# A first 3x3 convolution on TensorE: one f32 product per tap column, or three f16 products of high and low halves

## What was changed

The 3x3 convolution runs in f16. ScalarE scales the pixels by the factor that normalises them and centres them in place (`scale_x`), and copies them to f16 in a second instruction (`high_x`); GpSimd subtracts that copy from the f32 pixels to give the low halves (`low_x`), four times for each unit, after bands 1, 3, 5 and 7. The taps are split in two as well (`copy_wrow`), and high and low tap lie beside each other in one 32-bit word, so that a band is still one GpSimd multiplication of as many 32-bit elements by a 0/1 mask. TensorE makes nine f16 products for each sample in place of three f32 ones; a weight operand is every second f16 of the band. The odd quads' results are evacuated by ScalarE (four activations each), the even ones' by VectorE. The f32 pixels have two buffers in place of four, free once `low_x` has read them, and SyncE issues the loads of a unit in other places of its program. The means, factors and hidden vectors of a group come from tables that the first block stores to DRAM and `load_tables` reads back. The first block gets a few small instructions for these tables and for a bound of the weights.

```diff
@@ -77,6 +77,11 @@
 SX = 2.0 ** 8
+W0_MAX = 2.0 ** 14
+TABLES = 3
+XT = 2
 SW = 2.0 ** 16
...
@@ -211,7 +234,14 @@
         link(dve.tensor_tensor(s["hm"][:], s["rs"][:], s["t1"][:], ALU.mult))
         link(dve.tensor_copy(s["rs"][:], s["hm"][:]))
         dve.tensor_tensor(s["pooled"][:], s["dev"][:], s["rs"][:], ALU.mult).then_inc(to_psum, 1)
+        link(dve.tensor_tensor(s["t2"][:], s["vare"][:], s["rs"][:], ALU.mult))
+        link(dve.tensor_reduce(most["sd"][:], s["t2"][:], AX.X, ALU.max))
+        dve.tensor_tensor(most["sum"][:], most["sd"][:], most["up"][:], ALU.add).then_inc(to_psum, 1)
+        dve.tensor_scalar(tables[:, 0, :], s["rs"][:], SX, None, ALU.mult)
+        link(dve.tensor_tensor(s["t1"][:], s["gmean"][:], s["rs"][:], ALU.mult))
+        dve.tensor_scalar(tables[:, 1, :], s["t1"][:], -SX, None, ALU.mult)
+        dve.tensor_copy(tables[:, 2, :], s["gmean"][:]).then_inc(tables_ready, 1)
         dve.wait_ge(consts_loaded, 16 * 12)
         dve.tensor_scalar(col["rve"][:], bnvec[:, 3:4], EPS, None, ALU.add).then_inc(to_act, 1)
         dve.wait_ge(act_done, 2)
@@ -225,21 +255,28 @@
         dve.wait_ge(psum_ready, 3)
         dve.tensor_scalar(s["hlin"][:], ps[0:C, 4 * B:5 * B], bnvec[:, 2:3], col["bnscale"][:, 0:1],
                           ALU.subtract, ALU.mult).then_inc(to_act, 1)
+        dve.wait_ge(psum_ready, 4)
+        link(dve.tensor_copy(limit["bound"][:], pbound[:, 0:1]))
+        fog = first_of_group[:].unsqueeze(2).broadcast_to([C, G, B])
+        dve.tensor_tensor(wide[:], fog, s["t2"][:].unsqueeze(1).broadcast_to([C, G, B]), ALU.mult).then_inc(to_psum, 1)
+        link(dve.tensor_scalar(t["unscale"][:], limit["bound"][:], 1.0 / (SX * W0_MAX), None, ALU.mult))
+        link(dve.reciprocal(limit["r"][:], limit["bound"][:]))
+        for _ in range(2):
+            link(dve.tensor_tensor(limit["t"][:], limit["r"][:], limit["bound"][:], ALU.mult))
+            link(dve.tensor_scalar(limit["t"][:], limit["t"][:], -1.0, 2.0, ALU.mult, ALU.add))
+            link(dve.tensor_tensor(limit["r"][:], limit["r"][:], limit["t"][:], ALU.mult))
+        link(dve.tensor_scalar(limit["r"][:], limit["r"][:], W0_MAX, None, ALU.mult))
+        link(dve.tensor_tensor(most["identity"][:], bnvec[:, 6:7], limit["r"][0:C, :], ALU.mult))
         dve.wait_ge(act_done, 3)
         link(dve.tensor_scalar(s["hm"][:], s["hsig"][:], bnvec[:, 4:5], bnvec[:, 5:6], ALU.mult, ALU.add))
-        fog = first_of_group[:].unsqueeze(2).broadcast_to([C, G, B])
-        dve.tensor_tensor(wide[:], fog, s["gmean"][:].unsqueeze(1).broadcast_to([C, G, B]), ALU.mult).then_inc(to_psum, 1)
-        dve.wait_ge(psum_ready, 4)
+        link(dve.tensor_scalar(s["hm"][:], s["hm"][:], limit["r"][0:C, 0:1], None, ALU.mult))
+        dve.wait_ge(psum_ready, 5)
         pw = pwide[:].rearrange("p a n -> p (a n)")
-        link(dve.tensor_scalar(t["negmean"][:], pw, -1.0, None, ALU.mult))
-        dve.tensor_tensor(wide[:], fog, s["rs"][:].unsqueeze(1).broadcast_to([C, G, B]), ALU.mult).then_inc(to_psum, 1)
-        dve.wait_ge(psum_ready, 5)
-        link(dve.tensor_tensor(t["hidden"][:], pw[0:C, :].rearrange("p (g b) -> p g b", b=B),
-                               s["hm"][:].unsqueeze(1).broadcast_to([C, G, B]), ALU.mult))
-        hid = t["hidden"][:].rearrange("p g b -> p (g b)")
-        link(dve.tensor_scalar(hid, hid, bnvec[:, 6:7], None, ALU.add))
+        dve.scalar_tensor_tensor(hidden[:], pw[0:C, :].rearrange("p (g b) -> p g b", b=B), most["identity"][:, 0:1],
+                                 s["hm"][:].unsqueeze(1).broadcast_to([C, G, B]), ALU.mult, ALU.add).then_inc(tables_ready, 1)
     @block.scalar
     def _(act):
...
@@ -339,10 +377,17 @@
     def sb(name, shape, dt=F32):
         return ctx.enter_context(nc.sbuf_tensor(name, shape, dt))
-    xt = [sb(f"xt{k}", [H, XB, W]) for k in range(XCHUNKS)]
-    band0 = [sb(f"band0_{i}", [H, QB * K0, W0]) for i in range(2)]
+    xt = [sb(f"xt{i}", [H, XB, W]) for i in range(XT)]
+    x_hi = [sb(f"x_hi{k}", [H, XB, W], F16) for k in range(XCHUNKS)]
+    x_lo = [sb(f"x_lo{k}", [H, XB, W], F16) for k in range(XCHUNKS)]
+    band0 = [sb(f"band0_{i}", [H, QB * K0, W0, 2], F16) for i in range(2)]
     wmix = sb("wmix", [C, B * K0 * K0])
-    wrow = [sb(f"wrow{i}", [H, B * K0 * K0]) for i in range(2)]
+    wrow = [sb(f"wrow{i}", [H, B * K0 * K0, 2], F16) for i in range(2)]
+    HI, LO = 1, 0
+    table = [sb(f"table{i}", [H, TABLES, B]) for i in range(2)]
+    hidden = [sb(f"hidden{i}", [C, B]) for i in range(2)]
+    w2 = [sb(f"w2_{i}", [C, GC * K0 * K0]) for i in range(2)]
+    level = [sb(f"level{i}", [H, B]) for i in range(2)]
     x1row = [sb(f"x1row{i}", [H, B, W]) for i in range(2)]
     strip = [sb(f"strip{j}", [H, SR, W]) for j in range(LOOP)]
     norm = [sb(f"norm{i}", [H, FILL, TR, TCOL]) for i in range(2)]
...
@@ -464,9 +516,21 @@
     def _(sp):
         def load(v, k):
-            need(sp, conv0_quad, QUADS * (v.u - 1) + XB // QB * (k + 1))
+            need(sp, x_low, XCHUNKS * v.u + k + 1 - XT)
             src = d["x_rows"][bass.ds(v.u, 1), :, XB * k:XB * (k + 1), :]
-            sp.dma_start(xt[k][:], src.rearrange("a h b w -> h (a b) w")).then_inc(x_loaded[k], 16)
+            sp.dma_start(xt[k % XT][:], src.rearrange("a h b w -> h (a b) w")).then_inc(x_loaded[k % XT], 16)
+        def load_tables(v):
+            need(sp, evac0_even, QUADS // 2 * GC * (v.group - 1))
+            need(sp, evac0_odd, QUADS // 2 * GC * (v.group - 1))
+            row = d["tables"][bass.ds(GC * v.group, 1), :]
+            sp.dma_start(table[v.gslot][:].rearrange("p i b -> p (i b)"),
+                         bass.AP(row.tensor, row.offset, [[0, H], [1, TABLES * B]],
+                                 runtime_checks=row.runtime_checks)).then_inc(table_in[v.gslot], 16)
+            sp.dma_start(w2[v.gslot][:], d["w2rot"][:, bass.ds(GC * K0 * K0 * v.group, GC * K0 * K0)]
+                         ).then_inc(hidden_in[v.gslot], 16)
+            sp.dma_start(hidden[v.gslot][:], d["hidden"][bass.ds(v.group, 1), :, :].rearrange("a c b -> (a c) b")
+                         ).then_inc(hidden_in[v.gslot], 16)
         def store(v):
             need(sp, evac1_done, BANKS * (v.u + 1))
@@ -501,9 +565,13 @@
         def step(turn, j):
             a, n, o = Unit(turn, j), Unit(turn, j + 1), Unit(turn, j + 6)
-            b = Unit(turn, j - 1)
+            b, w = Unit(turn, j - 1), Unit(turn, j + 5)
+            if o.real and o.c == 0:
+                load_tables(o)
             if n.real:
                 load_taps(n)
+            if w.real:
+                load(w, 3)
             if a.real:
                 halo_copies(a, 2)
                 halo_copies(a, 3)
@@ -511,15 +579,14 @@
                 store(b)
             if o.real:
                 load(o, 0)
-                load(o, 1)
             if n.real:
                 halo_copies(n, 0)
             if o.real:
-                load(o, 2)
+                load(o, 1)
             if n.real:
                 halo_copies(n, 1)
             if o.real:
-                load(o, 3)
+                load(o, 2)
         units(sp, step)
         store(Unit(TURNS - 1, LOOP - 1))
@@ -529,12 +596,32 @@
     @block.scalar
     def _(act):
-        def centre(v, k):
-            need(act, x_loaded[k], 16 * (v.u + 1))
-            for b in range(XB):
-                ins = nc.scalar.activation(xt[k][:, b, :], xt[k][:, b, :], ACT.Identity,
-                                           bias=t["negmean"][:, bass.ds(B * v.group + XB * k + b, 1)])
-            ins.then_inc(centred, 1)
+        def scale_x(v, k):
+            need(act, x_loaded[k % XT], 16 * (XCHUNKS // XT * v.u + k // XT + 1))
+            need(act, table_in[v.gslot], 16 * (v.turn + 1))
+            x = xt[k % XT]
+            for i in range(XB):
+                b = XB * k + i
+                ins = nc.scalar.activation(x[:, i, :], x[:, i, :], ACT.Identity, bias=table[v.gslot][:, 1, b:b + 1],
+                                           scale=table[v.gslot][:, 0, b:b + 1])
+            ins.then_inc(scaled, 1)
+        def high_x(v, k):
+            need(act, scaled, XCHUNKS * v.u + k + 1)
+            need(act, conv0_quad, QUADS * (v.u - 1) + XB // QB * (k + 1))
+            nc.scalar.activation(x_hi[k][:], xt[k % XT][:], ACT.Copy).then_inc(x_high, 1)
+        def evac0(v, q):
+            need(act, conv0_quad, QUADS * v.u + q + 1)
+            if q == 1:
+                need(act, level_set, v.u + 1)
+                need(act, stripped, XCHUNKS * (v.u - 1))
+            for i in range(QB):
+                b = QB * q + i
+                ins = nc.scalar.activation(x1row[v.slot][:, b, :], p0[q % 2][:, i, :], ACT.Identity,
+                                           bias=level[v.slot][:, b:b + 1], scale=t["unscale"][:, 0:1])
+            ins.then_inc(evac0_odd, 1)
         def root(v):
             need(act, vare_ready, v.group + 1)
@@ -568,24 +655,37 @@
             if a.real:
```

(118 more changed lines are left out.)

18 lines of the change are left out of this document (13 added, 5 removed).

## What the kernel has to compute

```python
def _gn(v, G=32, eps=1e-5):
    B_, C_, H_, W_ = v.shape
    g = v.reshape(B_, G, C_ // G, H_, W_)
    m = jnp.mean(g, axis=(2, 3, 4), keepdims=True)
    s = jnp.var(g, axis=(2, 3, 4), keepdims=True)
    return ((g - m) / jnp.sqrt(s + eps)).reshape(v.shape)
...
# layer 0: a 3x3 depthwise convolution whose weights depend on the sample
pooled = jnp.mean(gn_x, axis=(2, 3))
h1 = (pooled @ w1.T - running_mean) * jax.lax.rsqrt(running_var + BN_EPS) * gamma + beta
wdyn = (jax.nn.sigmoid(h1) @ w2.T + b2).reshape(B, 96, 3, 3)
x = x + depthwise(gn_x, wdyn) + bias[None, :, None, None]
# layer 1: a fixed 9x9 depthwise convolution, one kernel for each channel
x = x + depthwise(_gn(x), diffusion_kernel(diff_metric))
```

## The kernel as it stood

| what | value |
|---|---|
| median of 3 runs | 4560.57 us (4559.28 to 4564.36) |
| the profiled execution, its time and its span | 4557.05 us, 4555.3 us |
| granted TensorE clock, mean | 0.992 |
| busy: PE, DVE, POOL, ACT | 85%, 76%, 56%, 41% of the span |
| `conv0` matmuls (L780), f32, 18432 records | 2248.9 us busy |
| `band` (L611), POOL, 768 instructions | 2461.1 us busy, mean 3206 ns |
| `centre` (L535), ACT, 3072 instructions | 937.2 us busy, mean 391 ns |
| `evac0` (L641), DVE, 768 instructions | 565.9 us busy, mean 737 ns |
| the chain that ended last, PE L780 and PE L822 (`conv1`) | 40% and 24% of the span |
| the chain that ended last, SPq and DMA | 8% and 3% of the span |

### Profiler output for the unedited kernel

One profiled execution on the slowest core, in us unless ns is written; L12 is line 12 of the kernel. 1 busy time (PEld: TensorE's weight loads), 2 busy tenths in 40 slices (PEclk: granted clock), 3 DMA queues, 4 the chain that ended last, 5 costly groups with the idle time before them and its releaser, 6 DMA issues.

```text
span 4555.3 us, 119878 instructions
## 1 busy us (share of the span) xinstructions
PE 3886.2 (85%) x42978; PEld 3716.9 (82%) x42978; DVE 3443.2 (76%) x4865; ACT 1879.6 (41%) x4652; POOL 2539.8 (56%) x919
## 2 busy tenths in 40 slices
PE   0000489999999999999999999999999999999986
PEld 0000389999999999999999999999999999999985
DVE  8999677777777777777777777777777777777773
ACT  0000144544444454444444444444444444444432
POOL 1000386666666666666666666666666666666640
PEclk9999999999999999999999999999999999999998
DMA  9999336766666666666776666666766667666766
GB/s 398 428 428 428 139 90 143 167 159 162 152 162 157 159 154 162 161 160 152 165 165 157 161 154 166 158 158 151 165 158 158 153 164 165 157 162 152 163 144 155
DMA packets 667137, 830.25 MB, mean 182 GB/s; under 512 B 75600, under 2 KB 641584, under 8 KB 641872
## 3 DMA queue, kind: packets, MB, share of 16 engines
q1 hardware_dynamic: 666224, 820.69, 68.4%
q10 hardware_dynamic: 224, 0.70, 0.0%
HBM read 430.40 MB, written 202.03 MB: 139 GB/s over the span
## 4 chain that ended last, share of the span: by engine, by line
PE 72%; SPq 8%; DMA 3%; issue 3%; DVE 1%; ACT 1%; DVEq 0%; ACTq 0%
PE p L780 40%; PE p L822 24%; PE pt L790 6%; SPq L483 4%; DMA halo_top<-tile_lo 2%; DMA xt<-in_x_dram 2%; SPq L498 1%; PE pw L770 1%; SPq L475 1%; SPq L495 1%; ACT xt L535 0%; ACT tile_hi L558 0%; DVE tile_lo L711 0%; SPq L469 0%; DVE x1row L641 0%
## 5 line engine op out<-in xcount | busy, mean ns | idle before, releaser
L611 POOL TENSOR_TENSOR band<-mask,wrow 128x1548 f32<-128x1548 f32 x768 | 2461.1, 3206 | 1349.3 <-PE p L780 1330.0
L780 PE MATMUL p<-xt,band 128*128 128x127 f32 (+1 forms) x18432 | 2248.9, 279 | 15.4 <-ACT xt L535 8.3
L780 PEld LDWEIGHTS p<-xt,band 128*128 128x128 f32 x18432 | 2120.3, 192 | 23.1 <-ACT xt L535 11.9
L711 DVE TENSOR_TENSOR tile_lo<-pt,tile_hi 128x512 f16<-128x512 f32 x768 | 510.1, 687 | 804.1 <-ACT tile_hi L558 737.7
L822 PE MATMUL p<-taps_hi,tile_hi 128*128 128x192 f16 (+2 forms) x4224 | 1023.9, 247 | 84.8 <-DMA halo_top<-tile_lo 74.0
L535 ACT ACTIVATE xt<-xt,negmean 128x128 f32<-128x128 f32 x3072 | 937.2, 391 | 360.4 <-DMA xt<-in_x_dram 360.4
L558 ACT ACTIVATE tile_hi<-pt 128x512 f16<-128x512 f32 x768 | 444.4, 591 | 1431.3 <-PE pt L790 1430.9
L822 PE MATMUL p<-taps_lo,tile_hi 128*128 128x192 f16 (+2 forms) x4224 | 1020.4, 246 | 0.0
L822 PE MATMUL p<-taps_hi,tile_lo 128*128 128x192 f16 (+2 forms) x4224 | 982.4, 245 | 0.0
L650 DVE STREAM_TRANSPOSE strip<-x1row 128x1024 f32<-128x1024 f32 x384 | 877.2, 2284 | 0.0
L822 PE MATMUL p<-taps_bottom,halo_bottom 96*128 96x48 f16 (+2 forms) x4224 | 741.6, 186 | 0.0
(11 more groups left out here) (109 smaller groups left out, 1253.1 us busy)
## 6 DMA issues: line engine op xcount, KB each, us to landing
piece<-in_x_dram SPq DMA_DIRECT2D x96, 2048.0 KB, 22.1
xt<-in_x_dram SPq DMA_DIRECT2D x384, 512.0 KB, 5.2
out_dram<-strip SPq DMA_DIRECT2D x384, 512.0 KB, 7.3
halo_bottom<-tile_hi SPq DMA_DIRECT2D x768, 80.0 KB, 2.2
halo_top<-tile_hi SPq DMA_DIRECT2D x768, 80.0 KB, 2.1
halo_bottom<-tile_lo SPq DMA_DIRECT2D x384, 80.0 KB, 2.1
halo_top<-tile_lo SPq DMA_DIRECT2D x384, 80.0 KB, 2.1
taps_hi<-padded_taps SPq DMA_DIRECT2D x96, 124.0 KB
```

The source lines that it names most:

```text
L611: nc.gpsimd.tensor_tensor(band0[q % 2][:].rearrange("p n (a j) -> p n a j", j=K0), t["mask0"][:].rearrange("p (a j) -> p a j", j=K0).unsqu ...
L711: dve.tensor_tensor(tile_lo[:, tiles_of(f), 0:H], pt[f % 2][:], tile_hi[:, tiles_of(f), 0:H], ALU.subtract).then_inc(lo_done, 1)
L780: ins = nc.tensor.matmul(p0[q % 2][:, b, a:e], band0[q % 2][:, b * K0 + dx, 0:H], image[:, a + dx - 1:e + dx - 1], start=k == 0, stop=k == 2)
```

## Measured

The edit cost 16.5% of the run time.

The changed kernel took 5313.53 us (median of 4 runs, 5300.54 to 5321.75) against 4560.34 us, 1.1647 times as long (95% interval 1.1622 to 1.1672). The prediction, 4450 us in a range of 4250 to 4610, missed in direction as well as in size.

What follows compares the result with a forecast made beforehand. TensorE was taken to bound steady units, with GpSimd as long at 35 us after the change. 4560 us, less 130 over 91 units, plus 50 for start and tables, gave about 4480; likeliest 4450, range 4250 to 4610.

Steps and rivals of the forecast that it cites:

- The saving on TensorE: First convolution, steady units: 36 f16 matmuls of 128 columns take 2.05 us, not 2.76; 5.7 us less a unit.
- The load ahead of the edge copies: SyncE's last pixel load waits for the second low half; edge copies land at 14 us, TensorE wants them at 9.
- The start: Five first steps, bound by GpSimd: four low halves lengthen each by 8.5 us, some 40 us; tables add about 10.
- The mixed weights: Counted only within GpSimd's 35 us of a steady unit, with 8 bands and four low halves.
- The clock: Steady unit: waits give back about 4.5 of the 5.7 us saved, leaving 39 us; no clock term.
- GpSimd's low halves: Four in each unit on GpSimd, each 1024 elements against a band's 1548, so 2.1 us each.
- The other side: Low half, load and edge copies land 2.5 us later still; 41.3 us a unit, 4680 us; chance of slower 0.24.
- my own sum: Whole kernel: 4560 - 130 + 50, about 4480 us; likeliest put at 4450 as waits may overlap better.
- The 40.4 us of a unit: Length of a steady unit before the change, taken as the starting point, with TensorE nearly always busy.

## Afterwards

### Why the prediction was wrong

**The main cause.** In each unit (one channel of all samples) the change saves TensorE an estimated 5.7 us and gives back 13.6 us. TensorE is idle for 10.2 us of a unit where it was idle for 0.9, and its clock, at 1.00 before, is 0.89 on the mean with those waits, which adds about 4.3 us to its own work. A unit of the steady stretch takes 48.9 us in place of 41.0. Between the first 9x9 product and the last 3x3 one that makes 701 us, and the start is 56 us longer. Of the 10.2 us idle, 3.7 are spent on the copies of the tile edges, 3.7 on the mixed weights and 1.3 at the start of a group. These waits come in large part from instructions that stand, in the program order of their engine, behind others that wait or are held up; no engine is full, GpSimd being busy for 63% of the span and TensorE for 70%. The order of one short GpSimd instruction alone is worth 299 us, and filling two of the waits, which brings the clock back, 309 us.

**The saving on TensorE: right.** I took 36 f16 products of 128 columns to need 2.05 us in place of 2.76. In the trace a quad's products at full clock take 2.0 us, from 2226.16 to 2228.17. Reading every second f16 as the weight operand costs nothing that shows: such a weight load took 98 ns in the median, and one of the 9x9 convolution, whose weights are packed, 96 ns. The Trainium skill, page "TensorE: Matmul & The Clock Gate", section "Weight-path perf modes", lists the columns that the fast weight load reads as packed or strided; the trace agrees with a spacing of 0.056 us between products.

**The load ahead of the edge copies: right that it happens, wrong in its weight.** I predicted that SyncE would issue the load of the last pixels only after GpSimd's second low half, and that TensorE would wait some 5 us for the edge copies behind it. It waits 4.45 us in the step read, 3.7 us a unit on the mean. But I put all of this wait down to the load. The tiles that are copied came late too, behind a VectorE instruction of 3.09 us, and in the step read the first copy started 1.8 us after they were ready. With that load issued behind the copies the wait fell from 3.7 to 2.3 us a unit, and the kernel still took 5315.1 us (one run), as ScalarE then waited 427 us of 3000 for pixels and not 147. With the load left out altogether, and its pixels missing from the result, it took 5187.4 us (one run).

**The start: the number right, the reason only in part.** I gave the first five steps 40 us, for four low halves in each, and the tables 10 us; the start is 56 us longer, and GpSimd is busy for 141 of 150 us there. But with seven eighths of the low halves left out the first 9x9 product came only 11 us earlier, at 722.4 us in place of 733.5, where their time would be 34 us. What else holds the start up is open.

**The mixed weights: the step that failed first.** I counted the 0.7 us instruction that mixes the next unit's weights in GpSimd's sum, and did not look at where it went: from behind band 3 to behind band 5 and a low half that waits for ScalarE. TensorE has a small matmul that needs it after quad 4, and stands 3.7 us in each unit. With the instruction back behind band 3, and nothing else changed, the wait was gone and the kernel took 5014.9 us (one run), 299 us less. It is the largest single order.

**The clock: the second step that failed.** I added waits to the unit as if the rest kept its speed. After a wait of 4.45 us, products of 256 columns start 0.21 us apart where 0.12 us is their pace, so 1.2 GHz for 2.4 GHz. With products of zeros put ahead of the two waits, and nothing taken away, the granted clock went from 0.90 to 0.97 over the run, and the kernel took 5004.4 us, 309 us less, by doing more. The Trainium skill, page "TensorE: Matmul & The Clock Gate", Part 1, describes a gate that passes half of the clock's pulses to an idle array and all of them to a busy one; the trace agrees, with 0.21 us after the wait and 0.12 us in a busy stretch. A microsecond of waiting cost TensorE about 1.5 us here (9.3 us of added waits and 4.3 us of clock).

**VectorE held up by GpSimd: not in the prediction at all.** The table of 32 elements that VectorE now makes in each unit took 3.1 us, and steps of a chain of one element per partition took up to 3.2 us; with the mixed weights early and the last load left out, one of them took 8.07 us and ended together with three GpSimd instructions that ran back to back. The kernel before had this too, but mostly in one step of the chain (3.0 us in the median) for each group of three units. With the table moved to ScalarE and the chain written with one tensor to read, its steps took 0.21 us and the kernel 5199.4 us, 114 us less, though two steps of the variance that were left alone were now held up in their place (2.8 and 1.9 us). Writing the table and the chain as scalar_tensor_tensor, with two tensors to read, changed nothing: 5306.5 us.

**GpSimd's low halves: the size right, the kind of cost wrong in part.** I expected 2.1 us each; they took 2.14. With seven eighths of them left out the kernel took 4875.9 us, 438 us less, where their time alone would be 657 us. So they are the largest single ingredient. They stand ahead of the mixed weights and of the last load. The wait for the weights fell from 3.7 to 2.2 us a unit in that run, and the wait for the edge copies stayed at 3.7. How the 438 us divide between the amount of work and its place is not shown.

**The other side.** My strongest way to a slower kernel, 4680 us, had one wait made longer, and the likeliest time was put 30 us under my own sum because waits might overlap better. The 40.4 us of a unit that I started from was one unit of the kernel before; the mean is 41.0. The truth was three kinds of wait with the clock on top. The gains of the single edits (299 us for the early weights, 309 for the filled waits, 114 for table and chain, 126 without the last load, 438 with small low halves) can't be added, as they share the same waits: with the early weights and the later load together the kernel took 4984.7 us. What holds the rest of it up, about 420 us over before, is not settled. GpSimd still held VectorE up for 8 us in each group of three units there, and TensorE stood 6.7 us behind that. No run had the early weights without a hold of VectorE.

### What to carry to other kernels

When a change puts new instructions into an engine's program, list what stands behind each of them and who waits for that, the shortest instructions included; a sum of busy times can't tell that a 0.7 us instruction costs 3.7 us. Price a new wait of TensorE with the clock it loses, and test the price by filling the wait with products that nobody reads. When moving one blocked instruction gains nothing, look at whether its wait has come up on another engine before calling the cause refuted, and whether what stands behind it was ready at all.

### What the runs showed of the hardware

- A VectorE instruction that reads two tensors in SBUF and starts while GpSimd works stands until a GpSimd instruction has ended. A product of 128x1 elements, which takes 0.16 us with GpSimd idle, took up to 3.2 us in the changed kernel, within one GpSimd instruction, and 8.07 us in another, through three back to back. What decides between the two is open. With one tensor and a column as the factor it takes 0.21 us beside GpSimd. VectorE instructions with one of their inputs in PSUM kept their 0.7 us. The Trainium skill, page "SBUF — State Buffer", section "Who interferes with whom", states that two SBUF inputs contend with a GpSimd instruction that reads SBUF, and calls the shared pair of ports an exclusive lock; the traces agree, with 8.07 us in place of 0.16, and show that the wait can span several GpSimd instructions.
- A tensor_scalar of 128x32 f32 elements, with one tensor to read, was held as well, 3.09 us on the mean, and not the 128x1 ones. The same page of the Trainium skill and the same section counts tensor_scalar among those that can enter a mode with two ports; no run here shows which mode this one took. On ScalarE the same table took 0.34 us.
- Products of zeros raised the granted clock of the steady stretch from 0.89 to 0.98.
